# The first layer's products of a block in three lots instead of seven, between the units of the build stage

**Profile.** One profiled execution on the slowest core, in us unless ns is written; L12 is line 12 of the kernel. 1 busy time (PEld: TensorE's weight loads), 2 busy tenths in 40 slices (PEclk: granted clock), 3 DMA queues, 4 the chain that ended last, 5 costly groups with the idle time before them and its releaser, 6 DMA issues.

```text
span 2589.6 us, 35751 instructions
## 1 busy us (share of the span) xinstructions
PE 1754.5 (68%) x12044; PEld 1102.8 (43%) x12044; DVE 1286.0 (50%) x3794; ACT 542.7 (21%) x1672; POOL 1204.6 (47%) x1287
## 2 busy tenths in 40 slices
PE   2889986898994667777674555655578655555554
PEld 1666653555653344444442333333345333333332
DVE  4776645933555456556543545554533234333431
ACT  2666751212432111122120000000012100000000
POOL 1000000000003777777746777777710277777775
PEclk6788887999997798889986766666679666666665
DMA  5465559795997244444433111111125211111111
GB/s 153 188 240 180 226 207 340 317 396 218 321 316 195 64 138 132 122 123 146 131 115 105 26 26 26 26 26 26 26 98 200 76 27 28 28 28 28 28 28 21
DMA packets 128393, 333.16 MB, mean 129 GB/s; under 512 B 75592, under 2 KB 82864, under 8 KB 108093
## 3 DMA queue, kind: packets, MB, share of 16 engines
q1 hardware_dynamic: 87665, 289.20, 32.1%
q0 software_dynamic: 40608, 42.35, 8.3%
HBM read 154.83 MB, written 176.62 MB: 128 GB/s over the span
## 4 chain that ended last, share of the span: by engine, by line
POOL 43%; PE 22%; issue 17%; DVE 8%; DMA 7%; ACT 2%; SPq 1%; POOLq 0%; ACTq 0%; DVEq 0%
POOL msgs L776 43%; PE sum_ps L1266 7%; PE tab_ps L1243 4%; DMA table_t65a<-table_two 2%; DMA dense_w<-dense_w_d 2%; PE tab_ps L1495 1%; PE tab_ps L1379 1%; PE sum_ps L1618 1%; PE tab_ps L1594 1%; PE sum_ps L1379 1%; PE tab_ps L1596 1%; DVE under_mark L1684 1%; DVE cell_hot L1771 1%; SPq L636 1%; PE sum_ps L1442 1%
## 5 line engine op out<-in xcount | busy, mean ns | idle before, releaser
L1442 PE MATMUL sum_ps<-hot,msgs 128*64 128x200 f32 x2496 | 732.9, 461 | 500.9 <-DMA msgs<-table_t,rows_now 206.4
L1442 PEld LDWEIGHTS sum_ps<-hot,msgs 128*64 128x64 f32 x2496 | 436.7, 187 | 742.9 <-DMA msgs<-table_t,rows_now 223.5
L776 POOL DMA_INDIRECT msgs<-table_t65a,rows_now x416 | 400.0, 962 | 670.0 <-DMA table_t65a<-table_blk 543.5
L776 POOL DMA_INDIRECT msgs<-table_t,rows_now x416 | 392.7, 944 | 286.1 <-DMA table_t<-table_blk 159.6
L776 POOL DMA_INDIRECT msgs<-table_t65b,rows_now x416 | 392.8, 944 | 159.0 <-issue 125.9
L2040 DVE TENSOR_SCALAR hot<-aux_ps,rel_now,w_now 128x200 f32<-128x200 f32 x832 | 340.1, 476 | 2.7
L1243 PE MATMUL tab_ps<-cell_hot,src_hot 64*128 64x50 bf16 (+1 forms) x3522 | 176.6, 241 | 56.4 <-DVE cell_hot L1771 48.3
L2054 DVE TENSOR_TENSOR acc<-acc,sum_ps 64x200 f32 (+1 forms) x78 | 27.5, 353 | 347.0 <-PE sum_ps L1442 342.4
L1243 PEld LDWEIGHTS tab_ps<-cell_hot,src_hot 64*128 64x128 bf16 x3522 | 155.2, 117 | 98.2 <-DVE cell_hot L1771 71.8
L1266 PE MATMUL sum_ps<-dense_w,x_nm 125*64 125x256 f32 (+1 forms) x1300 | 188.0, 409 | 0.4 <-DVE x_nm L1789 0.4
L2037 DVE TENSOR_SCALAR hot<-aux_ps,rel_now 128x200 f32<-128x200 f32 x416 | 145.0, 416 | 1.1 <-DVE rel_now L2025 0.2
(11 more groups left out here) (244 smaller groups left out, 2486.9 us busy)
## 6 DMA issues: line engine op xcount, KB each, us to landing
dense_w<-dense_w_d SPq DMA_DIRECT2D x24, 3200.0 KB, 13.1
dense_w_d<-dense_w SPq DMA_DIRECT2D x12, 3200.0 KB, 11.0
table_t65b<-table_blk SPq DMA_DIRECT2D x25, 924.0 KB
table_t65b<-table_blk SPq DMA_DIRECT2D x25, 896.0 KB
dense_c_d<-dense_c SPq DMA_DIRECT2D x12, 1600.0 KB, 14.5
cnt_in<-dense_c_d SPq DMA_DIRECT2D x12, 1600.0 KB, 7.4
table_t65a<-table_blk SPq DMA_DIRECT2D x13, 924.0 KB
table_t65a<-table_blk SPq DMA_DIRECT2D x13, 896.0 KB
```

The costliest lines, as they stand in the source:

```text
L776: pool.indirect_dma_start(out=msgs[:, u, j, :], out_offset=None, in_=table[:, :], in_offset=bass.IndirectOffsetOnAxis(ap=rows_now[:, u, j: ...
L1442: last = pe.matmul(sum_ps[u][0:D, 0:WIN], msgs[:, u, j, :], hot[:, u, j, :], start=(j == 0), stop=(j == TILE - 1))
```

**Timings so far.**

| what | value |
|---|---|
| time, median of 3 (lowest to highest) | 2591.97 us (2586.64 to 2600.03) |
| the profiled execution | 2591.47 us |
| its span | 2589.6 us |
| PE busy | 1754.5 us (68%) |
| DVE busy | 1286.0 us (50%) |
| ACT busy | 542.7 us (21%) |
| POOL busy | 1204.6 us (47%) |
| granted PE clock, mean | 0.782 |

**Computes.**

```python
def gin_layer(x, src, dst, ew, w1, b1, w2, b2):
    msg = x[src] * ew[:, None]
    agg = jax.ops.segment_sum(msg, dst, num_segments=x.shape[0])
    h = agg + x
    h = jax.nn.relu(h @ w1 + b1)
    return h @ w2 + b2
...
h = gin_layer(x, src, dst, edge_weight, w11, b11, w12, b12)
h = jax.nn.relu(h)
```

**Modification.** Within a block of 16 units, the 25 products come after units 4, 8 and 12 (counted from 0) as 8, 8 and 9, where they came after units 2, 4, 6, 8, 10, 12 and 14 as six lots of 4 and one of 1. The last block has only four units, and so the products of the block before it all come behind the loop, where 4 of them came inside it.

```diff
                     build(u)
-                    if g >= 1 and i >= 2 and i % 2 == 0:
-                        agg(g - 1, 4 * (i // 2 - 1), min(NB, 4 * (i // 2)))
+                    if g >= 1 and i in (4, 8, 12):
+                        agg(g - 1, 2 * i - 8, NB if i == 12 else 2 * i)
...
             gin_out(NDG - 3)
-            agg(NDG - 2, 4, NB)
+            agg(NDG - 2, 0, NB)
             turn_out(NDG - 3)
```

**Effect.** The edit cost 0.9% of the run time.

| | before | after |
|---|---|---|
| time, median (lowest to highest) | 2591.9 us (2586.64 to 2600.03) | 2617.66 us (2612.79 to 2621.9) |
| span of the profiled execution | 2589.6 us | 2615.1 us |
| PE busy | 1754.5 us | 1762.5 us |
| granted PE clock, mean | 0.782 | 0.779 |

The changed kernel takes 1.009 times as long, 95% interval 1.0067 to 1.0112: 25.7 us more by the medians, where 9 us were forecast. The time stands at the edge of the forecast range, whose top was 2617: the median is 0.7 us above it, and 1.009 times the kernel before, 2615.3 us, just inside.

What follows compares the result with a forecast made beforehand. The prediction took PE to set the pace in the build stage, with the change only moving its waits. Its terms, +9 +5 -5 = +9 us, gave 2601 us, 8 times in 10 between 2585 and 2617 us.

Steps and rivals of the forecast that it cites:

- PE sets the pace of the stage, and what the stage loses reaches the end: Build stage: PE is busy 46.38 of 50 us, and what the stage loses or gains reaches the end in full.
- Two to four more waits of 0.40 us for an eviction in each block, likeliest 9 us: Units running on without a lot: PE waits for PSUM evictions, 0.8 to 1.6 us more for each of 12 blocks.
- 10 to 19 us at most: Upper estimate for the added eviction waits over the 12 blocks; about 9 likelier, as DVE's own pauses cover some.
- DVE's count after the third unit is no longer covered by a lot, in five blocks: +5 us: Behind the third unit, PE stands 1 to 2 us longer while a count holds DVE, in five blocks: +5 us.
- Longer lots cover DVE's taking of the records, and its adding of the input finds the block's sum ready earlier: -5 us: Later lots twice as long, sum ready two units earlier: returns perhaps 5 of 20.1 us of waits for one-hots.
- Fewer switches between units and products save little: In the build stage, fewer switches between the two kinds of product on PE save little; no size given.
- Sum +9 us: Whole kernel: +9 eviction waits, +5 uncovered DVE count, -5 one-hot waits returned, giving 2601 us.
- The strongest way to the other side: Long lots let DVE refill all three buffers, most one-hot waits go, PE's clock stays up: about 2580 us.
- Between 2585 and 2617 us: Forecast range for the changed kernel's time, given 8 times in 10.

**Why the prediction was wrong in its size and right in its direction.**

Main cause: in the changed order PE runs through four and eight units of the build (24 small bf16 matmuls each) with no product of the first layer's sum between them, so it waits for ACT's evictions, and these waits and the runs let the granted PE clock fall to half, just before the long lots of products, whose matmuls take twice the time at that clock (0.43 us a pair in place of 0.215). With half of ACT's evictions left out, the new order cost 4.4 us in place of 25.7.

- *PE sets the pace of the stage, and what the stage loses reaches the end.* Right: the last block was stored 23.7 us later, the next loads started 25.5 us later, and the span grew by 25.5 us.
- *Two to four more waits of 0.40 us for an eviction in each block, likeliest 9 us.* Right in mechanism, and too small. In the ten blocks that have full work around them (the third to the twelfth), PE's idle time by the place of the unit it ended at shows new waits where the longer runs lie: 4.5 us before the ninth units, 3.2 before the thirteenth, 4.2 before the sixteenth and 2.6 before the second, in sum 14.5 us, and 1.2 us more before the third. That is 15.7 us, within the "10 to 19 us at most". The profile puts 6.4 of the 14.5 us down to evictions and 8.0 to one-hots; with half of the evictions left out about 1 us remains at these four places, so nearly all of it hangs on ACT.
- *DVE's count after the third unit is no longer covered by a lot, in five blocks: +5 us.* Right in sign and too large: such a wait before the fourth unit stood in three blocks, and went from 7.0 to 8.9 us. The old lot there had kept PE busy, but DVE still ended after it, so PE was waiting already.
- *Longer lots cover DVE's taking of the records, and its adding of the input finds the block's sum ready earlier: -5 us.* Right in sign and too small: the wait before the fourteenth unit, 3.8 us in these blocks, went to nothing, and so did the 5.2 us before the first units. There PE had waited for one-hots behind DVE's own wait for the sum (2.04 us until 206.81, for one). That is -9.0 us.
- *Fewer switches between units and products save little.* Too small: with 33 lots in place of 77 the products got back some 6.5 to 8 us of what the clock took.
- *Sum +9 us.* PE idled 8.7 us more, so as a sum of waits it came out, but by luck: in the ten blocks +15.7, +1.9 and -9.0 stand where +9, +5 and -5 were forecast. **The step that failed is the missing term for the clock.** The prediction priced a product at 0.27 us, or 0.5 us in a lot behind a wait, and carried no term for more lots falling into the second price; of the clock it spoke only on the other side, that long lots would keep it up. The second price was that of the half clock, as the two lots it was read from show in the kernel before (PE's busy time and matmuls, granted clock, DMA share, GB/s):

```profile
211.28:213.26 1.98, 1.98 (x12) 0.50 1.09 414
203.73:204.55 0.82, 0.82 (x10) 1.00 0.00 0
```

What the runs showed: 278 of 550 matmuls of products at half clock in place of 112, 166 more at 0.107 us each, 17.8 us. PE's busy time grew by 16.1 us in the stage, with what the fewer lots gave back already taken off. With pairs of extra products put into the runs of units, which leave the lots as long as they are, only 94 started at half clock, and the kernel was about 16 us faster (2603.96 us against 1.009 times 2596.49) though it did 110 products more.
- *The strongest way to the other side: fewer waits for one-hots and a clock that stays up, 2580 us.* Neither came: waits for one-hots were 23.3 us in place of 21.7, and the clock of the stage fell from 0.88 to 0.78.
- *Between 2585 and 2617 us.* The terms of the sum do not lead to the 25.7 us that were measured; that the time came out at the edge of the range is owed to the range's width.

The Trainium skill, "TensorE: Matmul & The Clock Gate", section "A second HAM failure mode: psum-queue depth-cycling", tells of a kernel that cycled through PSUM banks and stood idle for short moments between groups of matmuls so often that its clock swung between the two levels. This trace agrees in kind: waits of 0.33 to 0.51 us, and a clock that fell to half 24 times between the first and the twelfth store, and 14 times in the old order.

What stays open is how the loss of clock divides. Taking the waits for evictions away left 70 of the 166 additional slow matmuls, with PE's idle time the same in both orders (28.2 and 28.5 us from 75 to 370 us); but it also shortened ACT's part in every other place, and waits for one-hots (21 to 24 us) stood in both orders. How far the units alone, with no wait at all, would let the clock fall was not tried.

**What to carry to other kernels.**

Where two kinds of work share PE, and only one of them runs slower at half clock, as here, their order can set the clock at which the dear one runs: look at the granted clock over the very pieces that pay for it, not at its mean over the span (0.782 and 0.779 here, while the stage itself went from 0.88 to 0.78). Work that is spread between short units also hides the eviction of a two-buffer ring; gathered into lots it hid less here (11.7 us of waits for evictions in place of 4.3), though the fewer lots saved some 6.5 to 8 us. When the rows of a trace have two prices for one operation (0.27 and 0.5 us for a product here), ask for the granted clock over each, and count how many will fall under each price.

**What the runs showed of the hardware.**

Extra work made the changed kernel faster: 110 more products in the runs of units gained about 16 us, though 2603.96 us is still more than the 2596.49 us of the kernel before. And a unit of 24 small bf16 matmuls with 50 or 100 columns took 0.94 us at either level of the clock, while a pair of fp32 matmuls with 256 columns took 0.215 us at the full one and 0.43 us at half.
